# Cross-attention block with feed-forward on one core: score tiles, value products and maxima in another order

### Which function is being tuned?

```python
# x (16, 256, 128), ctx (16, 1601, 128), everything f32
def norm(x):  # over the last axis
    return (x - mean(x)) / sqrt(var(x) + 1e-5)

def attention(query, key, value):
    q, k, v = norm(query) * w1 + b1, norm(key) * w2 + b2, norm(value) * w3 + b3
    probs = softmax(einsum('bqd,bkd->bqk', q, k) / inv_scale_factor, axis=2)
    return norm(einsum('bqk,bkd->bqd', probs, v)) * w4 + b4

def ffn(x):
    x_prev = x shifted down by one row, zeros in row 0
    r = sigmoid((mu_r * x + (1 - mu_r) * x_prev) @ W_r.T)
    k = (mu_k * x + (1 - mu_k) * x_prev) @ W_k.T
    return r * (square(relu(k)) @ W_v.T)

x = x + tanh(g_xattn[0]) * attention(norm(x), ctx, ctx)
x = x + tanh(g_ffn[0]) * ffn(norm(x))
```

### Which lines change?

TensorE computes the query product after score tile 7 and not between 6 and 7; tiles 8, 9, 12 and 10 come before the key product and the receptance, and tile 11 alone behind them. The value products of the batch before are cut 3, 5, 3 and 2 (before 5, 5, 3), with the last two behind the subtraction of the maxima. On VectorE the maxima of banks 1 and 2 and the reading of the first value product move to the end of the iteration before, and the statistics are spread in another way. ScalarE copies the first bank of scores before it normalises x1. The split of the maximum becomes three tensor-tensor instructions over both query tiles in place of two tensor-scalar ones and one tensor-tensor. At the start the first context tiles are loaded ahead of the queries, the first batch's Newton steps are done by VectorE, the query constants stand before the statistics and the query matrix behind them, and two loads of constants are issued later.

```diff
@@ sync
                 if b.n == -2:
-                    load_xq(new)
+                    load_first_raw()
                     load_xt(new)
-                    load_first_raw()
+                    sp.wait_ge(raw_in[0], 16)
                     load_raw(b.shift(3))
@@ gpsimd
                 if b.n == -2:
                     query_roots(new)
-                    newton(new)
                     return
@@ tensor
                 do(scores, b, 6)
+                do(scores, b, 7)
                 do(queries, nxt)
-                do(scores, b, 7)
+                for i in (8, 9, 12, 10):
+                    do(scores, b, i)
...
                 do(key_product, old)
                 do(receptance, old)
-                for i in SCORE_ORDER[8:]:
-                    do(scores, b, i)
+                do(scores, b, 11)
...
-                    for n in range(0, 5):
+                    for n in range(0, 3):
                         do(pv, prev, 1, n)
                     do(transpose_tops, b)
...
-                    for n in range(5, 10):
+                    for n in range(3, 8):
                         do(pv, prev, 1, n)
                     do(transpose_top_cols, b)
...
-                    for n in range(10, KT):
+                    for n in range(8, 11):
                         do(pv, prev, 1, n)
                 for n in range(BANKS):
                     do(shift_scores, b, n)
+                if not prev.last():
+                    for n in range(11, KT):
+                        do(pv, prev, 1, n)
                 do(transpose_queries, nxt)
@@ scalar
+                act.dma_start(xq[0][:, :, :], x_tiles[0]).then_inc(xq_in[0], 16)
+
+            def load_late_constants():
                 act.dma_start(late_bc[:, :, :], norms[4:8, :].unsqueeze(0).broadcast_to([P, 4, D])).then_inc(late_consts_in, 16)
                 act.dma_start(w_t[:, :, :], w_ffn).then_inc(late_consts_in, 16)
...
                     roots(new)
+                    load_late_constants()
...
+                do(begin_tops, nxt)
                 do(normalise_x1, prev)
-                do(begin_tops, nxt)
                 do(copy_y, prev)
@@ vector
+            def first_newton():
+                c = Batch(0)
+                st = stats[0][:, :, :].rearrange("p j s -> p (j s)")
+                dve.wait_ge(stats_done, 1)
+                nc.vector.tensor_scalar(half_var[:, :], of_tiles(st, SQUARES)[:, 0:KT], -0.5 / D, -0.5 * EPS, ALU.mult,
+                                        ALU.add).then_inc(combined, 1)
+                dve.wait_ge(combined, 1)
+                dve.wait_ge(roots_done, 1)
+                nc.vector.tensor_tensor(newton_a[:, :], half_var[:, :], first_rstd[:, :], ALU.mult).then_inc(combined, 1)
+                dve.wait_ge(combined, 2)
+                nc.vector.tensor_tensor(newton_b[:, :], newton_a[:, :], first_rstd[:, :], ALU.mult).then_inc(combined, 2)
+                dve.wait_ge(combined, 4)
+                nc.vector.scalar_tensor_tensor(rstd[0][:, 0:KT], newton_b[:, :], 1.5, first_rstd[:, :], ALU.add,
+                                               ALU.mult).then_inc(combined, 1)
@@ split_maximum
-                for t in range(QT):
-                    bias = q_b2[c.parity][:, t:t + 1]
-                    last = nc.vector.tensor_scalar(top_cols[:, t, :, 0:1].bitcast(f32r),
-                                                   top[:, t:t + 1].unsqueeze(2).broadcast_to([P, GROUPS, 1]), bias, bias,
-                                                   ALU.add, ALU.subtract)
-                last.then_inc(top_split, 1)
-                dve.wait_ge(top_split, c.upto(2, 1))
-                nc.vector.tensor_tensor(top_cols[:, :, :, 1].bitcast(f32r),
-                                        top[:, :].unsqueeze(2).broadcast_to([P, QT, GROUPS]), top_cols[:, :, :, 0],
+                shape = [P, QT, GROUPS]
+                bias = q_b2[c.parity][:, :].unsqueeze(2).broadcast_to(shape)
+                nc.vector.tensor_tensor(top_biased[:, :, :], top[:, :].unsqueeze(2).broadcast_to(shape), bias,
+                                        ALU.add).then_inc(top_split, 1)
+                dve.wait_ge(top_split, c.upto(3, 1))
+                nc.vector.tensor_tensor(top_cols[:, :, :, 0].bitcast(f32r), top_biased[:, :, :], bias,
                                         ALU.subtract).then_inc(top_split, 1)
+                dve.wait_ge(top_split, c.upto(3, 2))
+                nc.vector.tensor_tensor(top_cols[:, :, :, 1].bitcast(f32r), top[:, :].unsqueeze(2).broadcast_to(shape),
+                                        top_cols[:, :, :, 0], ALU.subtract).then_inc(top_split, 1)
@@ vector, iteration
                 if b.n == -2:
                     statistics_x(new)
-                    statistics(new, range(0, FIRST_TILES // 2))
                     query_constants()
-                    statistics(new, range(FIRST_TILES // 2, PAIRS - 1))
+                    statistics(new, range(0, PAIRS - 1))
+                    query_matrix()
+                    first_newton()
                     return
                 if b.n == -1:
...
                     statistics_x(new)
+                    maximum(nxt, 1)
                     statistics(new, range(0, PAIRS - 1))
+                    maximum(nxt, 2)
                     gate_constants()
                     return
...
-                if not prev.last():
-                    do(read_values, prev, 0)
-                for bank in range(1, 3):
-                    do(maximum, b, bank)
                 if b.n == 0:
                     turn_rstd(nxt)
-                for bank in range(3, 6):
+                for bank in (3, 4, 5):
                     do(maximum, b, bank)
                 do(join_maxima, b)
                 do(maximum_of_last, b)
                 if b.n != 0:
-                    do(statistics, third, range(0, 1))
+                    do(statistics, third, range(0, 2))
                 do(split_maximum, b)
                 do(normalise_keys, nxt)
...
+                do(statistics, third, range(2, 3))
                 do(read_values, prev, 1)
...
                 do(variance, prev, 1)
-                do(statistics, third, range(1, 3))
+                do(statistics, third, range(3, 5))
                 do(shift_x1, prev)
-                do(statistics_x, third)
-                do(statistics, third, range(3, PAIRS - 1))
...
-                if b.last():
-                    read_values(b, 0)
+                do(statistics_x, third)
+                do(maximum, nxt, 1)
+                do(maximum, nxt, 2)
+                do(statistics, third, range(5, PAIRS - 1))
                 do(turn_rstd, new)
+                do(read_values, b, 0)
```

More of the change, by code:

```diff
@@ L148, in build @@
         tops, joined = sb("tops", [P, 2 * SQ]), sb("joined", [P, SQ])
-        top = sb("top", [P, QT])
+        top, top_biased = sb("top", [P, QT]), sb("top_biased", [P, QT, GROUPS])
         top_cols = sb("top_cols", [P, QT, GROUPS, 32])
@@ L465, in query_bias @@
                 if not c.first(2):
-                    pool.wait_ge(top_split, c.shift(-2).upto(2, 1))
+                    pool.wait_ge(top_split, c.shift(-2).upto(3, 2))
                 stand_alone()
@@ L535, in scores @@
                 if c.first(1):
-                    pe.wait_ge(first_keys, i // 4 + 1)
+                    pe.wait_ge(first_keys, max(i // 4 + 1, min(bank_of(i) - 1, len(FIRST_PARTS))))
                 else:
@@ L557, in transpose_top_cols @@
             def transpose_top_cols(c):
-                pe.wait_ge(top_split, c.upto(2, 2))
+                pe.wait_ge(top_split, c.upto(3, 3))
                 pe.wait_ge(half_zeroed, c.upto(1, 1))
@@ L946, in query_constants, with query_matrix @@
                                         ALU.mult).then_inc(q_consts, 1)
+            def query_matrix():
                 dve.wait_ge(q_consts, 8)
@@ L1209, in iteration @@
                     statistics(new, range(0, PAIRS - 1))
-                    statistics(third, range(0, 1))
+                    statistics(third, range(0, 2))
+                do(statistics, third, range(2, 3))
                 do(read_values, prev, 1)
@@ L1215, in iteration @@
                 do(centre_o, prev)
-                if not old.last():
+                if not (prev.last() or old.last()):
                     do(gated_value, old)
@@ L1220, in iteration @@
                 do(variance, prev, 1)
-                do(statistics, third, range(1, 3))
+                do(statistics, third, range(3, 5))
                 do(shift_x1, prev)
-                do(statistics_x, third)
-                do(statistics, third, range(3, PAIRS - 1))
+                if prev.last():
+                    gated_value(old)
                 if old.last():
```

### Where does the old version spend its time?

One profiled execution on the slowest core, in us unless ns is written; L12 is line 12 of the kernel. 1 busy time (PEld: TensorE's weight loads), 2 busy tenths in 40 slices (PEclk: granted clock), 3 DMA queues, 4 the chain that ended last, 5 costly groups with the idle time before them and its releaser, 6 DMA issues.

```text
span 317.5 us, 6093 instructions
## 1 busy us (share of the span) xinstructions
PE 279.0 (88%) x1845; PEld 238.6 (75%) x1845; DVE 234.2 (74%) x621; ACT 199.8 (63%) x533; POOL 113.9 (36%) x285
## 2 busy tenths in 40 slices
PE   7298898999999999998999989999989999999954
PEld 7187776787777778787777777788878787777943
DVE  0676978796969878786969688887879685857532
ACT  3141727677676759485876767694958677575652
POOL 2051332525161625335152616153352524040520
PEclk9789999999999999999999999999999999999997
DMA  7935966664739191935567392919360624000000
GB/s 181 331 93 125 337 179 203 147 213 132 244 70 304 54 301 42 255 102 212 166 149 227 85 286 58 298 48 256 102 242 8 157 96 129 0 18 2 17 19 17
DMA packets 50752, 46.85 MB, mean 148 GB/s; under 512 B 3872, under 2 KB 48544, under 8 KB 50720
## 3 DMA queue, kind: packets, MB, share of 16 engines
q1 hardware_dynamic: 50144, 45.73, 50.3%
q10 hardware_dynamic: 576, 0.73, 1.1%
HBM read 44.11 MB, written 2.34 MB: 146 GB/s over the span
## 4 chain that ended last, share of the span: by engine, by line
PE 43%; DVE 16%; issue 12%; POOL 9%; DMA 8%; ACT 6%; POOLq 0%; ACTq 0%; DVEq 0%
PE s_ps L548 16%; PE n_ps L598 12%; DMA rstd_rows<-rstd_line 6%; PE s_ps L528 6%; POOL mixed_k L454 3%; PE n_ps L655 3%; POOL mixed_r L454 3%; DVE tops L1043 2%; PE s_ps L673 2%; DVE stats L997 2%; ACT part_k L864 2%; DVE top_cols L1068 2%; PE n_ps L662 2%; ACT probs L844 2%; POOL r L488 2%
## 5 line engine op out<-in xcount | busy, mean ns | idle before, releaser
L598 PE MATMUL n_ps<-raw,probs 128*128 128x130 f32 x780 | 112.4, 276 | 1.3 <-DVE o L1085 1.3
L598 PEld LDWEIGHTS n_ps<-raw,probs 128*128 128x128 f32 x780 | 106.6, 191 | 6.4 <-DVE o L1085 1.7
L548 PE MATMUL s_ps<-q,keys_t 128*128 128x256 f32 x416 | 110.0, 380 | 1.2 <-issue 0.9
L844 ACT ACTIVATE probs<-s_ps,log_rstd 128x256 f32<-128x256 f32 x208 | 79.6, 515 | 9.6 <-PE s_ps L571 9.6
L1043 DVE TENSOR_TENSOR tops<-tops,s_ps 128x512 f32<-128x512 f32 x80 | 54.8, 685 | 26.8 <-PE s_ps L548 23.1
L548 PEld LDWEIGHTS s_ps<-q,keys_t 128*128 128x128 f32 x416 | 69.6, 191 | 6.1 <-issue 1.6
L488 POOL TENSOR_TENSOR r<-ve,minus_half 128x2 f32<-128x2 f32 x32 | 22.7, 710 | 104.1 <-DVE ve L1111 104.1
L997 DVE BATCH_NORM_STATS2 stats<-raw 128x6 f32<-128x256 f32 x112 | 40.3, 412 | 5.6 <-DMA raw<-in_ctx 5.5
L1031 DVE TENSOR_TENSOR keys_t<-ct,rstd_rows 128x1664 f32<-128x1664 f32 x15 | 28.4, 1893 | 4.0 <-DMA rstd_rows<-rstd_line 4.0
L827 ACT ACTIVATE s_ps<-zeros 128x256 f32<-128x256 f32 x16 | 6.2, 388 | 31.6 <-DVE top L1060 31.6
L872 ACT ACTIVATE k_relu<-n_ps 128x256 f32<-128x256 f32 x15 | 5.8, 384 | 21.5 <-PE n_ps L662 21.5
(11 more groups left out here) (114 smaller groups left out, 422.2 us busy)
## 6 DMA issues: line engine op xcount, KB each, us to landing
raw<-in_ctx SPq DMA_DIRECT2D x15, 832.0 KB, 10.8
ct<-in_ctx_t SPq DMA_DIRECT2D x15, 832.0 KB, 8.1
rstd_rows<-rstd_line SPq DMA_DIRECT2D x15, 832.0 KB, 6.5
xq<-in_x SPq DMA_DIRECT2D x16, 128.0 KB, 10.0
xt<-in_x_t SPq DMA_DIRECT2D x16, 128.0 KB, 8.0
out_x<-result SPq DMA_DIRECT2D x16, 128.0 KB, 1.8
raw<-in_ctx SPq DMA_DIRECT2D x1, 448.0 KB, 8.6
raw<-in_ctx SPq DMA_DIRECT2D x1, 384.0 KB, 7.3
```

The costliest lines, as they stand in the source:

```text
L548: nc.tensor.matmul(scores_at(i), keys_t[p][:, i * P:(i + 1) * P], q[p][:, :], start=begins, stop=True, skip_group_check=True).then_inc(sco ...
L598: last = nc.tensor.matmul(u_at(c, t), probs[c.parity][0:r, i, t * P:(t + 1) * P], raw[c.ring][0:r, i, :], start=n == 0, stop=n == KT - 1, ...
L844: nc.scalar.activation(probs[p][:, i, :], scores_at(i), ACT.Exp, bias=log_rstd[p][:, i:i + 1]).then_inc(exp_done, 1)
```

### How long did it take before?

| | before |
|---|---|
| time, median of 3 | 321.47 us (321.14 to 321.49) |
| profiled execution: its own time, its span | 319.38 us, 317.5 us |
| TensorE matmul busy, weight load busy | 279.0 us (88%), 238.6 us (75%) |
| VectorE busy | 234.2 us (74%) |
| ScalarE, GpSimd busy | 199.8 us (63%), 113.9 us (36%) |
| mean granted TensorE clock | 0.981 |
| DMA | 46.85 MB, mean 148 GB/s |

### What was expected?

The prediction expected the key-root loop (17.55 us) to bind in about twelve batches: 321.5 + 3.1 - 1.8 (last three batches) - 1.8 (start-up) - 1 (first batches) = about 320, taken as 319.5 us, range 311.5 to 325.0.

### Did it help?

New time over old: 1.018, so slower.

The changed kernel took 327.13 us (median of 4, 325.71 to 328.73) against 321.47 us (321.14 to 321.49). The ratio is 1.018, 95% interval 1.0116 to 1.0244: slower by 1.8%. The profiled execution took 325.74 us with a span of 324.0 us, against 317.5 us of span before.

A forecast was written before the change was run, and what follows sets the result against it.

The forecast's parts named there:

- The loop through the key roots: VectorE from keys to turned roots 9.4 us, issue 1.65, row read 6.5: 17.55 us a batch, 0.26 over today's.
- the start-up: Before the first keys and in the first batches: gains of 1.8 us and 1 us were forecast.
- twelve batches: Batches in which the loop through the key roots was expected to bind, adding 3.1 us.
- 1.8 for three: Last three batches, where loads thin out: TensorE's gain of 0.6 us each is kept, -1.8 us.
- TensorE alone: Middle batches if only TensorE bound: about 16.7 us each against 17.29, by filling its waits.
- The way to be slower that it named: Row read lands in 7 us or more under other loads; loop 18.05 us in twelve batches, time 325.5 us.
- a loop that never binds: Case in which the key-root loop never limits the batches: time about 311 us.
- the first Newton steps: Start-up: they move from GpSimd to VectorE, query constants precede the statistics; estimated at -1.8 us.
- steadier first batches: TensorE in the first batches: 1 us more off the time.
- the sum: All terms of the forecast added to the 321.5 us before: about 320 us.

### Why was the prediction wrong?

The prediction was 319.5 us with a range to 325.0; the kernel took 327.13 us, slower by 1.8%. The loop through the key roots was foreseen at about its price; the start-up, forecast as a gain, was a loss, and this is the step that failed.

**The main cause.** VectorE takes the maxima of banks 1 and 2 ahead of the last statistics and of the turned roots. With the two maxima moved back from batch 1 on, the changed kernel ran at 0.983 of the time before, with them in place at 1.018: 3.5 points, about 11 us, and this alone turned a gain into the loss. With the statistics of batch 1 moved ahead of the first maxima in the start-up it ran at 1.005, about 4 us better, and with both edits at 0.975. With only the turn moved, ahead of the two maxima and the last two statistics, it ran at 0.996, so some 7 of the 11 us came through the loop in which VectorE scales the keys and turns the next roots, and these are written to HBM as a line and read back for the next keys.

**The loop: right.** The prediction added two maxima to the 8.26 us from keys to turn and took off a statistics instruction, which gave 9.4 us; the trace shows 9.32. It put the whole loop at 17.55 us; a middle batch shows 17.00 and the mean of 15 batches is 17.45, against 17.29 before. It charged 3.1 us for twelve batches and took off 1.8 for three, 1.3 in all; measured are 2.48. Seen from the 16.7 us that it gave TensorE alone, twelve batches of 17.55 are 10.2 us, and undoing the two maxima gave back about 11. The way to be slower that it named did not come: it wanted the read of the roots to take 7 us or more, and the median landed in 6.2.

**What TensorE alone would reach: right, a little too careful.** The prediction said 16.7 us a batch. With the maxima back, an undisturbed batch takes 16.56 us. That the kernel with both edits took 312.87 us, near the 311 us given for a loop that never binds, is partly luck: the prediction's own terms add up to 309.7, and in that run VectorE still waited for the rows in 8 batches.

**The start-up: this step failed.** The prediction took 1.8 us off because the first Newton steps (they refine the roots) move to VectorE and the constants come earlier, and 1 us more for steadier first batches. Measured are 5.98 us more up to the first subtraction of maxima, a miss of 8.8 us. The loop added 1.2 us to the miss and the end took 2.0 off, which makes the 8.0 us between the sum (320.0, or 1.5 less than before) and the 6.5 us more of the trace.

Two things were overlooked. First, the same start-up puts the first maximum ahead of the statistics of batch 1, and VectorE runs in order: it stood 3.99 us at a maximum without scores, while before it did those statistics in that time. The turn of batch 1's roots came 4.22 us later. This is shown by two runs: undone in the changed kernel it gives back about 4 us, and put alone into the kernel before it costs 2.4 us (ratio 1.0076). It is not the whole: with it undone, the second batch's subtraction was still 3.46 us later than before in one trace and, with the later maxima moved back too, 2.72 in another; the cause of this rest stays open.

Second, the first keys did not come earlier, 17.47 us against 17.20. The prediction took GpSimd's Newton steps for the wait to be shortened. It was shortened: from the start of the query product to the keys it was 3.13 us against 3.69. But the product itself started later (14.34 against 13.51), for VectorE waited until 8.36 us for the queries, now loaded behind the first context tiles (3.14 before), and built the query matrix behind all seven statistics. ScalarE takes the roots only after a step that reads this product. How much the later loads cost by themselves was not tried.

**The clock: missing from the sum.** TensorE's granted clock fell in or after its long waits. Windows of the changed kernel (us of the window, busy us of PE, PEld, DVE, ACT, POOL, clock, DMA share, GB/s):

```profile
32.00:37.00 5.00, 4.13 (x20) 4.14 (x20) 1.65 (x6) 0.77 (x2) 0.00 (x0) 0.50 0.87 199
...
232.00:236.00 4.00, 4.00 (x18) 3.61 (x18) 3.57 (x13) 2.64 (x8) 1.11 (x2) 0.57 0.41 108
```

The kernel before had 1.00 in the same first window. The first fall came while TensorE stood still for 3.38 us, up to 32.87: the clock was 0.98 from 30 to 31 us, 0.50, the level of 1.2 GHz, from 31 to 37, and 1.00 again from 38. In it ten matmuls took 2.34 us that took 1.28 in the kernel before, and the way from the transpose to the first subtraction was 1.74 us longer; this is part of the 5.98 us. At 232 the fall followed this wait for VectorE's reading, itself behind a late row read:

```profile
231.80 1.18 PE L598 MATMUL n_ps<-raw,probs 128*128 128x130 f32 x6 [1.75 <-DVE o L1112]
```

From one subtraction of the maxima to the next, that batch took 19.69 us. By the clock of its window, an estimate, (1 - 0.57) x 4 = 1.7 us of it were lost on top of the wait. It was the longest of 14 such waits, and the clock fell after no other. So a wait behind the loop can cost more than its own length. The Trainium skill, "TensorE: Matmul & The Clock Gate", section "What's actually happening", says that a gate passes the full or half of the 2.4 GHz by how busy the array has been; the windows agree, with 0.50 and 1.00.

**The end: a gain nobody forecast.** Behind the last subtraction the changed kernel is 1.96 us shorter. Of this 1.52 us are there before any clock falls: the last transpose of y on TensorE starts 15.82 us after that subtraction, and 17.34 in the kernel before, where it waited 3.39 us for ScalarE. Only then did the clock fall in the kernel before, and in the changed one it did not. Windows of the kernel before, then of the changed kernel:

```profile
308.00:312.00 4.00, 3.98 (x19) 3.43 (x20) 1.27 (x3) 1.57 (x4) 0.73 (x1) 0.59 0.10 31
```

```profile
290.00:324.00 34.00, 25.65 (x193) 22.59 (x191) 16.21 (x48) 18.91 (x49) 9.26 (x13) 1.00 0.06 17
```

So the clock can account for at most the other 0.44 us.

### What carries over to other kernels?

Before moving an instruction on an in-order engine, list what stands behind it until the next hand-over: two maxima of 0.7 us each cost 11 us here, some 7 of them because a line of roots left for a write and read of some 8 us behind them, and that loop had only 0.9 us to spare. Hand over first what starts a long transfer, then do the work that nobody waits for. Read the start-up and the steady state of a diff as two changes: the same move was made in both, and in the start-up the engine stood still for 4 us in which it used to do work that the next batch needed. And before pricing a shorter chain, ask whether its first link comes earlier: the Newton steps were shortened, but the roots they start from stood behind a step that had become later.

### What did the runs show of the hardware?

A small GpSimd instruction grew from 0.21 to 1.92 us when it started just after VectorE's long product of two SBUF tensors. Changed kernel, one beside a maximum, which has one of its inputs in PSUM, and one under the product that began at 175.39 us:

```profile
44.49 0.21 POOL L415 TENSOR_SCALAR newton_a<-newton_b 128x13 f32<-128x13 f32 x1 [0.22 <-POOL newton_b L410]
...
175.43 1.92 POOL L415 TENSOR_SCALAR newton_a<-newton_b 128x13 f32<-128x13 f32 x1 [0.22 <-POOL newton_b L410]
```

The Trainium skill, "SBUF — State Buffer", section "Who interferes with whom", says that a VectorE instruction with two SBUF inputs contends with a GpSimd instruction that reads SBUF and that the later one waits; the trace agrees, 1.92 us beside 1.89. It was not what ended the batch: the roots were ready at 177.65 us, and the next line was written at 184.94.
